# Six buffers and written-out loops between two graph convolutions, and ScalarE copies for the turned weights

### Which function is being tuned?

```python
xn = layernorm(x)
norm = 1 / clip(degree, 1)
# first convolution: feat = xn @ fc1_w.T, 8 heads of 32, softmax over the edges of each node
h0 = gat_conv(xn, src, dst, fc1_w, attn_l1, attn_r1, bias1, heads=8, out_feats=32)
h1 = relu(h0 + norm * (xn @ wb0.T + bb0))
# second convolution
h2 = gat_conv(h1, src, dst, fc2_w, attn_l2, attn_r2, bias2, heads=1, out_feats=256)
gnn = h2 + norm * (concat([xn, h1]) @ wb1.T + bb1)
x = x + gnn + mix(xn)
x = x + ffn(layernorm(x))          # 8 experts
```

### What does the change do?

In `finish_first` the rings of `z` and x hold six pairs instead of four, SyncE loads pair p + 6 once `base` of pair p is ready, and the loops of all five engines are written out in full. In `prepare` ScalarE copies the turned blocks out of PSUM, ahead of its other work; VectorE makes the masks and the spread attention vectors first, then the ends of the edge tiles and the first moments, and then the rest of the weight fold.

```diff
     def vector(self, dve):
         m, mask, head_of, spread, fp = self.m, self.mask, self.head_of, self.spread, self.fp
-        me = Chain(dve, self.own)
+        me = self.me = Chain(dve, self.own)
...
         me.wait()
         dve.sem_inc(self.folded, 1)
+
+    def scalar(self, act):
         for q, (_frm, to) in enumerate(self.blocks):
-            dve.wait_ge(self.turned, q + 1)
-            dve.tensor_copy(to, self.tp[q % 4][:, 0:P]).then_inc(self.copied, 1)
+            act.wait_ge(self.turned, q + 1)
+            act.copy(to, self.tp[q % 4][:, 0:P]).then_inc(self.copied, 1)
+
+    def vector_late(self, dve):
+        m, fp, me = self.m, self.fp, self.me
         dve.wait_ge(self.folded, 2)
...
+                fold.vector(dve)
                 steps.vector_ends(dve)
                 start = Chain(dve, own)
                 moments(start, 0, 0, 0, 0)
-                fold.vector(dve)
+                fold.vector_late(dve)
...
             def _(act):
                 fold.load(act)
+                fold.scalar(act)
...
     PAIRS = NT // 2
+    RING_P = 6
     with ExitStack() as scope:
-        z = sb(nc, scope, "z", [NODES_T, 4, 2, 2, D])
+        z = sb(nc, scope, "z", [NODES_T, RING_P, 2, 2, D])
...
-        xr = sb(nc, scope, "x_again", [NODES_T, 4, 2, D])
+        xr = sb(nc, scope, "x_again", [NODES_T, RING_P, 2, D])
...
                 def turn(p, u, i, at):
                     sp.wait_ge(base_ready, p + 3)
-                    spread_rows(sp, of_pair(m.base_d, p), base[:, u % 2], base_sent[u % 2])
-                    if at + 4 < PAIRS:
-                        load(p + 4, u)
+                    spread_rows(sp, of_pair(m.base_d, p), base[:, p % 2], base_sent[p % 2])
+                    if p + RING_P < PAIRS:
+                        load(p + RING_P, u)
...
-                for p in range(1, 4):
+                for p in range(1, RING_P):
                     load(p, p)
-                walk(nc.sync, turn, 4, (5,))
+                for p in range(PAIRS):
+                    turn(p, p % RING_P, p // RING_P, p)
```

More of the change, by code:

```diff
@@ L1550, in finish_first @@
         pZ = [ps(nc, scope, f"qZ{k}") for k in range(2)]
-        inn = [m.sem(f"skip_in{u}") for u in range(4)]
+        inn = [m.sem(f"skip_in{u}") for u in range(RING_P)]
         h_ready, hT_done, hT_ready = m.sem("h1_ready"), m.sem("h1T_done"), m.sem("h1T_ready")
         proj_done, base_ready, psum_used = m.sem("second_done"), m.sem("base_ready"), m.sem("second_psum_used")
-        x_in = [m.sem(f"x_again_in{u}") for u in range(4)]
+        x_in = [m.sem(f"x_again_in{u}") for u in range(RING_P)]
         norm_ready, z_scaled = m.sem("norm_ready"), m.sem("z_scaled")
@@ L1593, in turn @@
                                      m.zeros[0:NODES_T, 0:C2].rearrange("p (a c) -> p a c", a=1).to_broadcast([NODES_T, 2, C2]))
-                walk(nc.gpsimd, turn, 4, (5,))
+                for p in range(PAIRS):
+                    turn(p, p % RING_P, p // RING_P, p)
             @block.vector
@@ L1633, in turn @@
                     me = Chain(dve, own, p, 6 if more else 2, start.n if more else start.n + 4 * (PAIRS - 2))
-                    v, fill = place(u, i, 4, 2)
+                    v, fill = p % 2, p // 2
                     if more:
                         dve.wait_ge(hT_done, p + 1)
-                        finish(me, p + 2, *place(u, i, 4, 4, 2), v)
+                        finish(me, p + 2, *divmod(p + 2, RING_P)[::-1], v)
                     dve.wait_ge(proj_done, p + 1)
@@ L1647, in _ @@
                     finish(start, p, p, 0, p)
-                walk(nc.vector, turn, 4, (5,))
+                for p in range(PAIRS):
+                    turn(p, p % RING_P, p // RING_P, p)
             @block.tensor
@@ L1660, in turn @@
                 def turn(p, u, i, at):
-                    v = u % 2
+                    v = p % 2
                     if at + 1 < PAIRS:
@@ L1675, in _ @@
                 turn_h(0, 0)
-                walk(nc.tensor, turn, 4, (5,))
+                for p in range(PAIRS):
+                    turn(p, p % RING_P, p // RING_P, p)
             @block.scalar
@@ L1699, in turn @@
                     if at + 3 < PAIRS:
-                        scale_skip(p + 3, *place(u, i, 4, 4, 3))
+                        scale_skip(p + 3, *divmod(p + 3, RING_P)[::-1])
                     act.wait_ge(proj_done, p + 1)
@@ L1717, in _ @@
                 take_turned(0, 0)
-                walk(nc.scalar, turn, 4, (5,))
+                for p in range(PAIRS):
+                    turn(p, p % RING_P, p // RING_P, p)
 def route(nc, m, out):
```

### What did one profiled run look like?

One profiled execution on the slowest core, in us unless ns is written; L12 is line 12 of the kernel. 1 busy time (PEld: TensorE's weight loads), 2 busy tenths in 40 slices (PEclk: granted clock), 3 DMA queues, 4 the chain that ended last, 5 costly groups with the idle time before them and its releaser, 6 DMA issues. The chain is left out here.

```text
span 3118.9 us, 60422 instructions
## 1 busy us (share of the span) xinstructions
PE 2560.9 (82%) x14583; PEld 1887.1 (61%) x14583; DVE 2119.1 (68%) x6096; ACT 1483.8 (48%) x4092; POOL 1825.3 (59%) x1929
## 2 busy tenths in 40 slices
PE   5978878888888886775888888898888863999998
PEld 4746555555555554654666666676766653666665
DVE  5557777777777777655777777777777883455555
ACT  1357776767777774444454454544445310212221
POOL 2277777777777773127777777777777445111111
PEclk9968888878888888886998898899989955999999
DMA  6766655656666553675555555555555355222320
GB/s 175 237 181 170 170 166 166 168 168 170 170 169 171 168 165 90 200 216 150 153 160 150 158 156 159 152 144 153 153 153 155 92 157 145 79 55 74 82 60 7
DMA packets 287262, 457.36 MB, mean 147 GB/s; under 512 B 75632, under 2 KB 201902, under 8 KB 286992
## 3 DMA queue, kind: packets, MB, share of 16 engines
q0 software_dynamic: 94800, 238.85, 28.3%
q1 hardware_dynamic: 175084, 199.83, 21.6%
q10 hardware_dynamic: 17108, 15.64, 1.6%
HBM read 374.20 MB, written 82.56 MB: 146 GB/s over the span
## 5 line engine op out<-in xcount | busy, mean ns | idle before, releaser
L1150 POOL DMA_INDIRECT conv_rows<-tab,idx_all x1664 | 1595.3, 959 | 554.4 <-issue 484.9
L1398 DVE TENSOR_TENSOR acc<-acc,ps_conv_pA 125x265 f32 (+1 forms) x1664 | 698.7, 420 | 354.5 <-PE ps_conv_pA L1501 226.0
L1501 PE MATMUL ps_conv_pA<-conv_wr,conv_hot 128*125 128x265 f32 x1664 | 589.9, 475 | 7.7 <-DVE acc L1398 3.2
L1501 PE MATMUL ps_conv_pA<-conv_rows,conv_hot 128*125 128x257 f32 x1664 | 550.2, 436 | 35.4 <-issue 28.6
L1501 PEld LDWEIGHTS ps_conv_pA<-conv_wr,conv_hot 128*125 128x125 f32 x1664 | 341.2, 224 | 113.9 <-issue 37.3
L1501 PEld LDWEIGHTS ps_conv_pA<-conv_rows,conv_hot 128*125 128x125 f32 x1664 | 318.6, 208 | 103.9 <-issue 31.9
L1184 ACT ACTIVATE conv_hot<-iota,dl_all 128x125 f32<-128x125 f32 x832 | 261.6, 385 | 109.5 <-PE ps_conv_pA L1501 107.9
L2174 POOL DMA_INDIRECT out_dram<-ye,who x64 | 79.0, 1234 | 384.7 <-DVE ye L2145 376.7
L1339 DVE TENSOR_TENSOR conv_wr<-conv_rows,ps_conv_pX 128x1056 f32<-128x1056 f32 x208 | 258.7, 1244 | 0.7 <-ACT ps_conv_pX L1193 0.7
L1335 DVE TENSOR_SCALAR conv_hot<-iota,dl_all,conv_ex 128x125 f32<-128x125 f32 x832 | 233.6, 356 | 1.1 <-ACT conv_ex L1193 0.7
L2081 PE MATMUL ps_eY<-w,hTe 128*125 128x256 f32 x1024 | 224.8, 380 | 0.8 <-issue 0.8
(11 more groups left out here) (292 smaller groups left out, 3612.5 us busy)
## 6 DMA issues: line engine op xcount, KB each, us to landing
conv_dl_b<-step_dl SPq DMA_DIRECT2D x104, 512.0 KB
conv_rows<-tab,idx_all POOLq DMA_INDIRECT x1664
w<-in_L_ffn_w_dram SPq DMA_DIRECT2D x16, 1024.0 KB
z_d<-skip_out SPq DMA_DIRECT2D x50, 224.0 KB
z<-z_d SPq DMA_DIRECT2D x25, 448.0 KB
xbuf<-zeros SPq DMA_DIRECT2D x50, 162.5 KB
conv_flags<-step_flag SPq DMA_DIRECT2D x468, 8.1 KB
xr<-xbuf SPq DMA_DIRECT2D x16, 455.0 KB
```

The source lines that it names most:

```text
L1150: pool.indirect_dma_start(out=rows[:, slot, k, :], out_offset=None, in_=table[:, :], in_offset=bass.IndirectOffsetOnAxis(ap=m.idx_all[:, n ...
L1398: dve.tensor_tensor(part, part, pA[(u * GROUP + k) % len(pA)][0:NODES_T, 0:W].rearrange("p (a c) -> p a c", a=1), ALU.add).then_inc(add_do ...
L1501: pe.matmul(pA[(u * GROUP + k) % len(pA)][0:NODES_T, 0:W], hot[:, k, :], rows[:, u % RING, k, 0:C] if folded else wr[:, q % 2, k % CHUNK, ...
```

### What were the times without the change?

| | |
|---|---|
| median of three runs | 3120.61 us |
| the profiled execution, its own time | 3120.61 us |
| its span | 3118.9 us |
| mean granted TensorE clock | 0.867 of full speed |
| busy: TensorE, VectorE, GpSimd, ScalarE | 82%, 68%, 59%, 48% |
| `prepare`, about | 0 to 155 us |
| `finish_first`, about | 1237 to 1390 us |
| mean rate of transfers | 147 GB/s |

### What was expected?

Between the convolutions the four-deep ring's load chain was taken to bind, with TensorE next; 3120.6 − 17 (that stage) − 5.5 (first stage) = 3098 us, 8 times in 10 between 3089 and 3112.

### What happened to the run time?

Faster: a run takes 0.84% less time than it did.

The changed kernel takes 3095.88 us, the median of six runs (3092.32 to 3098.73); the kernel before takes 3121.47 us in its six runs. The ratio is 0.9916, with a 95% interval of 0.9904 to 0.9928: 0.84% faster. The predicted time was 3098 us. The profiled execution took 3094.2 us, its span is 3092.5 us, against 3120.61 and 3118.9 before.

What follows compares the result with a forecast made beforehand.

Steps and rivals of the forecast that it cites:

- That the ring binds, and not an engine or the memory: Between the convolutions: no engine is full; load, scaling and VectorE's work share two turns, and six buffers give four.
- The size of that gain: Between the convolutions: a pair falls from 5.60 to 4.85 us, 16 us over 21 pairs, plus 1 us at the start.
- the next limit: Between the convolutions, once the ring stops binding: TensorE, four groups of 1.04 us plus 0.6 us of transposes, 4.75 us a pair.
- The memory's limit: Between the convolutions, after TensorE: 1.28 MB a pair at 289 GB/s when full, or 4.4 us.
- The written-out loops add no work to a pair.: Between the convolutions: writing out the loops adds no work to a pair; no time was counted for it.
- The first stage, 5.5 us.: First stage: VectorE could start its second moments about 8 us earlier; SyncE's late x load leaves 5.5 us gained.
- The prediction's way to a slower end: Written-out bodies stall on instruction fetch, 1 us more for each of 25 pairs, giving 3140 us; slower had chance 0.03.

### Why the time fell as it did, and where the prediction was right or wrong

The main cause of the gain is the depth of the rings between the convolutions. With four buffers put back, and the loops left written out, that stage took 155.2 us and the kernel 3125.6 us; with six it takes 122.3 us and the kernel 3095.9 us (157.8 us and 3121.5 us before the change). With four buffers a load's latency, the scaling and VectorE's work shared two turns, the time of two pairs; with six ScalarE's waits for `z` in that stage fell to 6.3 us, from 42.1 us with four buffers and the loops written out and 39.5 us before the change.

**That the ring binds, and not an engine or the memory.** The prediction read this from ScalarE's idle ahead of its scaling. It was right: with four buffers the stage stayed at 155.2 us although the granted clock was 1.00 there from 1280 to 1320 us, as it is with six.

**The size of that gain, the step that failed.** The prediction put the next limit at TensorE with an estimated 4.75 us a pair, took 4.85 us, and counted 17 us; the stage gained 35.5 us, and a pair takes 4.06 us. It had added four row durations of 1.04 us. Such rows overlap: in the profile after, a group of four matmul records that starts at 1294.06 is given 1.03 us, and the next starts at 1294.93, 0.87 us later. Starts, not durations, give TensorE's pace: four times 0.87 us, plus about 0.5 us for the transposes, is 4.0 us. The trace of the kernel before had the same distance, behind the row of 1312.06 us that the prediction read:

```profile
1312.06 1.04 PE L1670 MATMUL ps_qA<-w2e,hT 128*125 128x258 f32 x4
1312.93 1.02 PE L1672 MATMUL ps_qZ<-wb1T,hT 128*125 128x256 f32 x4
```

The Trainium skill, "Perfetto Trace Analysis", section "Summary: the profiler window per engine type", says that the end of a TensorE record is an estimate. The overlap of 0.16 us between the two rows after the change fits that. The prediction also named the wrong engine as the next limit, by little: VectorE, which it did not price, now takes 4.05 us a pair with no wait, is busy for 18.93 of 20 us, and TensorE's weight loads wait for it. The memory's limit was too low as well: a rate of 240 GB/s at a share of 0.83 was scaled to 289 GB/s when full, and the stage then ran at 327 GB/s in one 20 us window, with the share at 1.06.

**"The written-out loops add no work to a pair."** True, and they take time away, which the prediction had at nothing: with six buffers and the hardware loops kept, a pair took 4.36 us in the loop and the stage 129.9 us, so writing them out is worth 7.6 us there. With four buffers it was worth nothing that shows: that stage took 155.2 us with the loops written out, and 155.1 and 157.8 us in two kernels with hardware loops.

**The first stage, 5.5 us.** Right in mechanism and size. With this part alone the kernel took 3114.0 us, 5.6 us less than before on the same chip (0.12% less by the ratio, 0.01% to 0.22%). VectorE's second moments came 8.5 us earlier, and the fourth ones only 3.2 us (37.34 against 40.56), since SyncE issued their load of x behind the tables of the edges, at 32.87 us. What stood in PSUM at 16.34 us were the first four of the 24 blocks only, but the rest follow as these are copied out, and ScalarE now began to copy at 17.14. By the end of the stage 4.9 us were left in the mean over eight profiles, 6.8 us in the pair of profiles compared here.

**The term that was missing.** The prediction counted nothing for the stages behind. The second convolution went from 1070.0 to 1084.7 us, though its code is the same. All but 2.4 us of that lies in the six steps over its loop's edge, where the program jumps back: 154.7 us before and 167.0 us after. Of those 12.3 us, 7.2 us lie where VectorE has a second stall, of 1.1 to 1.4 us, shortly behind the loop's head (from the carry to `conv_lz`, two instructions on, the six edges took 3.3 us in sum and now take 10.5). It comes from where the change put the loop in VectorE's program: 48 empty instructions ahead of it took the stall out of all six edges, and each part of the change alone, which leaves the loop at another place, has no such stall (1071.5 and 1073.0 us for the second convolution). The stall's whole worth is less than it seems: with the 48 empty instructions the second convolution took 1080.9 us, 3.8 us less, and the kernel's time did not show it (ratio 0.9910 against 0.9916). The prediction's way to a slower end put stalls on fetching instructions into the written-out code. That code ran faster than the loop; the stall came at the edges of an untouched loop behind it, together with one more transfer of instructions there than without it. That fits a fetch, and is not shown by a run that changes the fetch alone.

**What stays open.** The larger part of the second convolution's loss. It goes with long edges. In the six kernels with a changed stage between the convolutions, 11 of the 36 edges took 27.7 to 28.6 us, and in these TensorE was granted the lower clock, 1.2 GHz, for 12.4 to 13.5 us; the other 25 took 25.8 to 26.8 us, with the lower clock for 9.2 to 10.2 us. The two short edges of the changed kernel had the second stall as well and took 26.7 and 26.8 us, the four short ones with the 48 empty instructions 26.4 to 26.6 us without it. The clock fell while TensorE waited for VectorE: at one long edge of the changed kernel the wait ended at 1607.2 us after 8.4 us, and the lower clock was granted from 1602.1 to 1612.4 us. But in the kernel before and with the first stage's change alone, three edges with 13.4 to 13.5 us at the lower clock took only 26.1 to 26.4 us, so the clock's time alone does not settle it. What decides whether an edge is long was not isolated, nor why the changed kernel has four of them, the one with the 48 empty instructions two, and each part alone none.

The total, 3095.9 us for a forecast of 3098, is thus close by luck, because two misses cancel: 18.5 us too little for one stage, and 14.7 us not foreseen in another. The new stage between the convolutions alone took 3086.5 us, 1.04% less than before and faster than both parts together.

### What carries over to other kernels?

When a stage is bound by the latency of a load that a ring releases, count the turns between release and use, and take the next limit from the starts of successive rows, not from their durations: matmul records overlap. Measure how deep rings and written-out loops act together, since the cost of a loop only shows once the ring has stopped binding. After any change that adds or removes many instructions on an engine, compare the edges of later hardware loops, even those whose code is untouched; a few empty instructions ahead of a loop can take a stall away, though here the kernel's time did not show it.

### What did the runs show of the hardware?

- At each jump back in VectorE's program, in the second convolution of every kernel, VectorE stood still for 3.7 to 5.4 us. A second stall of 1.1 to 1.4 us came in the two kernels that have this loop at the same place of VectorE's program, at all twelve edges, and in none of the six that have it elsewhere. With it came one more transfer of instructions, 3.4 to 4.4 us behind the carry.
- TensorE's own stall at the same edge, 4.4 to 5.0 us, was there before the change and with the first stage's change alone, and absent in all six kernels with a different stage between the convolutions. The transfers of instructions on queue 8 in the second convolution fell with it, from 69 to 14. Its absence saved nothing by itself: with the new stage alone the six edges took 156.2 us, against 154.7.
- One core moved 300 to 327 GB/s in three windows of 20 us in the new stage, with the DMA share at 1.02 to 1.06. Before, 240 GB/s at a share of 0.83 had suggested 289 GB/s when full, which was too low.
- Successive groups of four matmuls in fp32, given 1.02 to 1.04 us each, started 0.87 us apart, before the change and after it.
